# Linear-attention stage of a four-stage model with transposed value products, separate denominators and a rearranged order of work, and output weights centred ahead of time

### What is the reference?

```python
q = elu(x @ Wq) + 1;  k = elu(x @ Wk) + 1;  v = x @ Wv      # 16 heads of 64
def step(carry, qkv_t):                                      # over the tokens of one sequence
    S = S + jnp.einsum('bhd,bhe->bhde', k_t, v_t)
    z = z + k_t
    num = jnp.einsum('bhd,bhde->bhe', q_t, S)
    den = jnp.einsum('bhd,bhd->bh', q_t, z) + 1e-6
    return (S, z), num / den[..., None]
y = y.reshape(b, t, 16 * 64) @ Wo

x = layernorm(x + L0_attn(x))     # stage 0: decaying attention, 16 heads of 8, gated
x = layernorm(x + L0_ffn(x))      # stage 1: 32 experts, routed, and a shared one
x = layernorm(x + L1_attn(x))     # stage 2: the one above
x = layernorm(x + L1_ffn(x))      # stage 3: 16 experts, routed, and a shared one
```

### What was edited?

In stage 2 the value products are turned round. `num` now has the state or the values as the stationary operand (64 columns of it) and the queries or scores as the moving one (128 columns), and writes the output already transposed, the heads of a pair in two banks and the two pairs of a unit on the lower and upper 64 partitions. So `yT` is gone. The denominators have a unit of their own, `den`, with 4 stationary columns for each product, at four partition offsets. VectorE takes the reciprocal, the rows go to DRAM and come back spread over 64 partitions each (two DMAs behind one another), and VectorE multiplies the numerator, copied from PSUM by ScalarE, with them. `U` computes for each head only its own 64 rows, and VectorE adds it from PSUM directly. The keys' copies move from VectorE to ScalarE. The `q` projections of the next group, which now has a second set of query buffers, and the scores of the next chunk stand between the units of this one. The steps of the tail are tied to named units.

The output weights of stages 1 to 3 have the mean over the output features subtracted once, on VectorE, in stages 0, 1 and 2; the steps `mean` and `c` of those layer norms (a 128x512 product on TensorE and a subtraction on VectorE for each group) are gone. The groups 2 to 5 of stages 0 and 2 are written out instead of looped.

```diff
-PARTS = {"q": 1, "kv": 4, "kT": 2, "sc": 4, "num": 3, "U": 3, "yT": 2}
+PARTS = {"kv": 4, "kT": 2, "sc": 4, "num": 4, "den": 1, "U": 2}
-    for c in range(NC):
-        order.append(("sc", c))
-        order.append(("U", c))
-        if c:
-            order.append(("yT", c - 1))
-        if c + 1 < NC:
-            order.append(("kT", c + 1))
-        order.append(("num", c))
-        if c + 2 < NC:
-            order.append(("kv", c + 2))
-    order.append(("yT", NC - 1))
+    for c in range(NC):
+        a, b, d = (nexts[3 * c + k:3 * c + k + 1] for k in range(3))
+        order += parts("num", c, 0) + parts("sc", c + 1, 0, 1) + parts("num", c, 1) + a
+        order += parts("num", c, 2) + parts("sc", c + 1, 2, 3) + parts("num", c, 3) + parts("den", c) + b
+        order += parts("U", c, 0) + parts("kv", c + 2, 0) + parts("U", c, 1) + parts("kv", c + 2, 1) + d
+        order += parts("kv", c + 2, 2, 3) + parts("kT", c + 2)
...
-    (("h1", 2), ("d0", 6), ("h2", 0), ("d1", 1), ("d2", 2), ("r", 3), ("mean", 0.5), ("c", 1), ("sq", 1),
-     ("var", 2), ("ve", 0), ("pow", 1.5), ("bc", 5), ("xo", 0)),
+    (("h1", 2), ("d0", 6), ("h2", 0), ("d1", 1), ("d2", 2), ("r", 3), ("sq", 1),
+     ("var", 2), ("ve", 0), ("pow", 1.5), ("bc", 6), ("xo", 0)),
...
-        with eng.Fori(0, (NG - 4) // 2) as b:
-            main(stage, b * 2 + 2, 0, hooked(stage, stage, b * 2 + 1, 1))
-            main(stage, b * 2 + 3, 1, hooked(stage, stage, b * 2 + 2, 0))
+        if stage % 2 == 0:
+            for g in range(2, NG - 2):
+                main(stage, g, g % 2, hooked(stage, stage, g - 1, 1 - g % 2))
+        else:
+            with eng.Fori(0, (NG - 4) // 2) as b:
+                main(stage, b * 2 + 2, 0, hooked(stage, stage, b * 2 + 1, 1))
+                main(stage, b * 2 + 3, 1, hooked(stage, stage, b * 2 + 2, 0))
...
+            def spread_denominators(g, c):
+                n, turn = g * NC + c, g * 2 + c // 2
+                wait_apart(sp, c_den, 2 * n + 2, passed_sp)
+                wait(sp, d_rb[c % 2], 32 * turn)
+                sp.dma_start(den_rows[c % 2].rearrange("q r h t -> (q r h) t"), rden[:, c % 2, :])\
+                  .then_inc(d_den[c % 2], 16)
+                wait_apart(sp, d_den[c % 2], 16 * (turn + 1), passed_sp)
+                wait(sp, c_yT, 2 * (n - 1))
+                for i in range(2):
+                    src = den_rows[c % 2, :, i:i + 1, :, :].rearrange("q i h t -> i q h t")
+                    sp.dma_start(rb[64 * i:64 * i + 64, c % 2, :, :, :], src.to_broadcast([64, 4, 2, CH]))\
+                      .then_inc(d_rb[c % 2], 16)
...
-                            pe.matmul(bank[4 + m][:, o_:o_ + 2 * W], q2[:, p, c * CH:(c + 1) * CH],
-                                      S2[:, p, :], start=True, stop=False)
-                            for h in range(2):
-                                last = pe.matmul(bank[4 + m][:, o_ + h * W:o_ + (h + 1) * W],
-                                                 probs[:, c % 2, 2 * p + h, :], v2[:, c % 2, 2 * p + h, :],
-                                                 start=False, stop=(h == 1))
+                    for i in range(2):
+                        for h in range(2):
+                            rows = slice(64 * h, 64 * h + 64)
+                            pe.matmul(bank[4 + h][64 * i:64 * i + 64, o_], S2[rows, 2 * m + i, 0:D2],
+                                      q2[mine][2 * m + i][rows, t0], start=True, stop=False)
...
+                    for h in range(2):
+                        for i in range(2):
+                            head = 2 * (2 * m + i) + h
+                            last = pe.matmul(bank[4 + h][64 * i:64 * i + 64, o_], v2[:, c % 2, head, 0:D2],
+                                             probs[:, c % 2, head, :], start=False, stop=True)
+                elif step == "den":
+                    for i in range(2):
+                        for q in range(4):
+                            pe.matmul(b[32 * q:32 * q + 4, 0:CH], S2[:, 2 * q + i, D2:VW], q2[mine][2 * q + i][:, t0],
+                                      start=(i == 0), stop=False)
+                        for h in range(2):
+                            for q in range(4):
+                                head = 2 * (2 * q + i) + h
+                                last = pe.matmul(b[32 * q:32 * q + 4, 0:CH], v2[:, c % 2, head, D2:VW],
+                                                 probs[:, c % 2, head, :], start=False, stop=(i == 1 and h == 1))
+                    last.then_inc(c_filled, 1)
-                            last = pe.matmul(b[:, o_:o_ + 2 * W], k2[:, c % 2, p * P:(p + 1) * P],
-                                             v2[:, c % 2, 2 * p:2 * p + 2, :], start=True, stop=True)
+                    for t in range(4):
+                        for h in range(2):
+                            head = 2 * (4 * m + t) + h
+                            last = pe.matmul(b[64 * h:64 * h + 64, t * VW:(t + 1) * VW],
+                                             k2[:, c % 2, head * D2:(head + 1) * D2], v2[:, c % 2, head, :],
+                                             start=True, stop=True)
...
+            def divide(g, c, k):
+                n = g * NC + c
+                if k == 0:
+                    dve.wait_ge(c_yn, 2 * n + 2)
+                    dve.wait_ge(d_rb[c % 2], 32 * (g * 2 + c // 2 + 1))
...
+                dve.tensor_tensor(yT2[:, 4 * k:4 * k + 4, c * CH:(c + 1) * CH],
+                                  yn[:, c % 2, quads, :, :].rearrange("p q h t -> p (q h) t"),
+                                  rb[:, c % 2, quads, :, :].rearrange("p q h t -> p (q h) t"),
+                                  ALU.mult).then_inc(c_yT, 1)
+                if step == "num" and c and m in (1, 2):
+                    divide(g, c - 1, m - 1)
...
+                    dve.tensor_scalar(den2[:, :], b[:, 0:CH], 1e-6, None, ALU.add).then_inc(c_den, 1)
+                    dve.reciprocal(rden[:, c % 2, :], den2[:, :]).then_inc(c_den, 1)
...
+            def centre(w, n, done):
+                mean = w_mean[:, 0:n]
+                dve.tensor_reduce(mean, w, AX.X, ALU.add).then_inc(centre_step, 1)
+                dve.wait_ge(centre_step, 2 * done + 1)
+                dve.tensor_scalar(mean, mean, 1.0 / E, None, ALU.mult).then_inc(centre_step, 1)
+                dve.wait_ge(centre_step, 2 * done + 2)
+                dve.tensor_tensor(w, w, mean[:, :, None].to_broadcast([P, n, E]), ALU.subtract).then_inc(centred, 1)
```

More of the change, by code:

```diff
@@ L39 @@
 H2, D2 = 16, 64
+VW = D2 + 4
 PAIRS = H2 // 2
@@ L98, with parts, loop2 @@
[L98 to L102, removed]
+PARTS = {"kv": 4, "kT": 2, "sc": 4, "num": 4, "den": 1, "U": 2}
+def parts(step, c, *only):
+    return [(step, c, m) for m in (only or range(PARTS[step]))]
+FIRST2 = [("q", p, 0) for p in range(PAIRS)] + parts("kv", 0) + parts("kv", 1, 0, 1) + parts("kT", 0)
+FIRST2 += parts("kv", 1, 2, 3) + parts("sc", 0) + parts("kT", 1)
+def loop2():
+    nexts = [("q", p, 0) for p in range(PAIRS)]
+    order = []
+    for c in range(NC):
+        a, b, d = (nexts[3 * c + k:3 * c + k + 1] for k in range(3))
[3 more added lines that the diff above has]
+        order += parts("kv", c + 2, 2, 3) + parts("kT", c + 2)
+    return order
@@ new lines @@
+LOOP2 = loop2()
+LAST2 = [u for u in LOOP2 if u[0] != "q" and u[1] < NC]
+LISTS2 = {"first": FIRST2, "loop": LOOP2, "last": LAST2}
+RING_JOBS = {k: [u for u in units if u[0] != "num"] for k, units in LISTS2.items()}
+PLACE = {k: {u: j for j, u in enumerate(jobs)} for k, jobs in RING_JOBS.items()}
+FEATURE = {k: {u: j for j, u in enumerate(u for u in units if u[0] == "q" or u[0] == "kv" and u[2] < 2)}
+           for k, units in LISTS2.items()}
+assert all(len(jobs) % RING == 0 for jobs in RING_JOBS.values())
@@ new lines, in job_at, with feature_at, list_of, four_before @@
+def job_at(kind, g, unit):
+    j = PLACE[kind][unit]
+    return j if kind == "first" else g * len(RING_JOBS["loop"]) + (len(RING_JOBS["first"]) + j)
+def feature_at(kind, g, unit):
+    j = FEATURE[kind][unit]
+    return j if kind == "first" else g * len(FEATURE["loop"]) + (len(FEATURE["first"]) + j)
+def list_of(g):
+    return "last" if isinstance(g, int) and g == NG - 1 else "loop"
+def four_before(kind, g, unit):
+    k = PLACE[kind][unit] - RING
+    if k >= 0:
+        return kind, g, RING_JOBS[kind][k]
+    if kind == "first":
+        return None
+    if isinstance(g, int) and g == 0:
+        return "first", 0, RING_JOBS["first"][k]
+    return "loop", g - 1, RING_JOBS["loop"][k]
@@ L104, with emptied @@
+def emptied(kind, g, unit):
+    step, c, m = unit
+    if step == "q" or step == "kv" and m < 2:
+        return "er", feature_at(kind, g, unit) + 1
+    if step == "kv":
+        return "v", g * 8 + (2 * c + m - 1)
+    if step == "den":
+        return "den", g * 8 + (2 * c + 1)
+    if step == "sc":
+        return "mask", g * 16 + (4 * c + m + 1)
+    return {"kT": "kT", "U": "add"}[step], g * 8 + (2 * c + m + 1)
```

(151 more changed lines are left out.)

356 lines of the change are left out of this document (157 added, 199 removed), and 5 rows, old and new, of the table TAIL.

### What did one profiled run look like?

How to read it: one execution, slowest core, us unless ns; L and a number is a source line. 1 busy time by engine, 2 the same in 40 slices (tenths; PEclk the granted TensorE clock), 3 DMA queues, 4 the chain that set the end, 5 groups by cost and what they waited for, 6 DMA issues and landing times.

```text
span 1598.0 us, 25811 instructions
## 1 busy us (share of the span) xinstructions
PE 1491.2 (93%) x8816; PEld 1165.8 (73%) x8816; DVE 977.9 (61%) x2358; ACT 599.9 (38%) x1115; POOL 393.3 (25%) x385
## 2 busy tenths in 40 slices
PE   8999899998899999997999989888999999889997
PEld 5666576766577777775978787868787878657775
DVE  4666666666755555555667565747575757475553
ACT  2111110114444444445343434343434343344443
POOL 2211111122455555551000000000000000145654
PEclk9999999999999999999999999999999999899999
DMA  7000000000000000001000000000000000000000
GB/s 270 1 1 1 1 0 0 1 1 0 1 1 1 1 0 0 1 1 45 1 1 1 1 2 1 2 2 1 1 2 1 1 1 1 1 1 14 14 14 14
DMA packets 3938, 16.10 MB, mean 10 GB/s; under 512 B 1544, under 2 KB 1552, under 8 KB 3088
## 3 DMA queue, kind: packets, MB, share of 16 engines
q1 hardware_dynamic: 3824, 14.63, 2.5%
HBM read 12.53 MB, written 2.10 MB: 9 GB/s over the span
## 4 chain that ended last, share of the span: by engine, by line
PE 75%; DVE 14%; issue 6%; ACT 3%; POOL 1%; DVEq 0%; DMA 0%; POOLq 0%; ACTq 0%; SPq 0%
PE bank L454 10%; PE bank L456 10%; PE bank L455 10%; PE bank L517 6%; PE bank L641 5%; PE bank L497 5%; PE bank L649 4%; PE bank L706 4%; PE bank L638 4%; PE bank L567 3%; PE bank L676 2%; PE bank L622 2%; PE bank L656 2%; PE bank L670 2%; PE bank L715 1%
## 5 line engine op out<-in xcount | busy, mean ns | idle before, releaser
L1014 DVE TENSOR_TENSOR ft<-fs,bank 128x512 f32<-128x512 f32 x192 | 132.0, 688 | 182.8 <-PE bank L456 175.7
L1259 POOL TENSOR_TENSOR h_lo<-y_or_h,h_hi 128x512 fp32r<-128x512 f32 x144 | 185.8, 1293 | 198.9 <-ACT h_hi L766 198.9
L840 ACT ACTIVATE fs<-bank 128x512 f32<-128x512 f32 x208 | 124.5, 598 | 261.7 <-PE bank L456 261.7
L454 PE MATMUL bank<-x_hi,w_hi 128*128 128x512 f32 x480 | 209.6, 437 | 7.1 <-issue 3.0
L456 PE MATMUL bank<-x_hi,w_lo 128*128 128x512 f32 x480 | 191.7, 399 | 0.0
L455 PE MATMUL bank<-x_lo,w_hi 128*128 128x512 f32 x480 | 190.7, 397 | 0.0
L641 PE MATMUL bank<-v,probs 128*128 128x65 f32 x1024 | 142.3, 262 | 0.0
L1326 POOL TENSOR_TENSOR rstd<-var,minus_half 128x4 f32<-128x4 f32 x32 | 32.5, 1017 | 427.1 <-DVE var L1221 427.1
L641 PEld LDWEIGHTS bank<-v,probs 128*128 128x128 f32 x1024 | 134.7, 192 | 0.0
L850 ACT ACTIVATE fs<-bank 128x512 f32<-128x512 f32 x128 | 78.7, 615 | 143.5 <-PE bank L456 142.9
L517 PE MATMUL bank<-probs,arena 128*128 128x128 f32 x1024 | 123.5, 276 | 0.7 <-DVE probs L960 0.7
(11 more groups left out here) (157 smaller groups left out, 2881.8 us busy)
## 6 DMA issues: line engine op xcount, KB each, us to landing
w_ffn<-in_w SPq DMA_DIRECT2D x1, 3264.0 KB, 22.4
XT<-in_x SPq DMA_DIRECT2D x1, 2048.0 KB, 11.0
out<-XT SPq DMA_DIRECT2D x8, 256.0 KB, 2.0
w_ffn<-in_w SPq DMA_DIRECT2D x1, 1728.0 KB, 7.1
w<-in_w SPq DMA_DIRECT2D x1, 1536.0 KB, 7.8
w<-in_sel SPq DMA_DIRECT2D x1, 1152.0 KB, 15.6
cst<-in_cst SPq DMA_DIRECT2D x1, 1024.0 KB, 6.6
w2o<-in_w2o SPq DMA_DIRECT2D x1, 512.0 KB, 7.7
```

Of the source, the lines that this page charges most:

```text
L454: pe.matmul(out_, w, x, start=start, stop=False)
L840: act.activation(fs[:, s % 2, :], bank[s % 2][:, :], ACT.Silu).then_inc(f_s[i], 1)
L1014: dve.tensor_tensor(dst, fs[:, s % 2, :], bank[2 + s % 2][:, :], ALU.mult).then_inc(f_t[i], 1)
L1259: pool.tensor_tensor(h_lo[:, s % 3, :], fh[s % 3], h_hi[:, s % 3, :].bitcast(F32), ALU.subtract).then_inc(f_hl[i], 1)
```

### How long did it take before?

| what | value |
| --- | --- |
| median time (range) | 1596.91 us (1596.76 to 1597.52) |
| the profiled execution, its own time and its span | 1599.8 us, 1598.0 us |
| mean granted clock of TensorE | 0.976 |
| busy over the span: TensorE, VectorE, ScalarE, GpSimd | 1491.2, 977.9, 599.9, 393.3 us |
| chain that ended last | TensorE 75%, VectorE 14%, issue 6%, ScalarE 3% |
| 960 to 1120 us, two groups of stage 2: TensorE, VectorE, ScalarE busy | 145.22, 99.94, 62.01 us of 160 |
| 400 to 700 us, stage 1: TensorE, VectorE, ScalarE busy | 293.15, 175.89, 143.94 us of 300 |
| longest piece of "issue" in the chain between 1000 and 1100 us | 2.31 us at 1048.02 us |

### What happened to the run time?

Faster: a run takes 5.1% less time than it did.

The kernel took 1515.57 us (1514.82 to 1518.66) where the one before took 1597.22 us in the same session: 81.65 us less, a ratio of 0.9489 with a 95% interval of 0.9473 to 0.9506. The profiled execution took 1515.39 us, its span 1513.4 us, at a mean granted clock of 0.983.

A forecast was written before the change was run, and what follows sets the result against it. TensorE was taken to bound stage 2, busy for 145 of 160 us in two groups. The terms 26 + 16 + 22 + 10 - 6 gave 68 us less, so 1529 us, with a range of 1490 to 1577.

The forecast's parts named there:

- New numerators, denominators and state: Stage 2, TensorE's list: narrow products share the array, 7.7 us a chunk instead of 8.5; 26 us saved over 32 chunks.
- Interleaving: Stage 2: of some 6 us in which TensorE idles in each group, 2 are won back; 16 us saved.
- A mean product: Layer norms, 24 groups: centred weights take 1.05 us each off TensorE, if centring fits VectorE's idle time; 22 us saved.
- Loops written out: Hardware loops of stages 0 and 2: about 2 us saved at each of six back edges; 10 us.
- The round trip of the denominators through DRAM: Stage 2: two DMAs take some 7 us, closely within the 8 or so until VectorE needs them; 6 us charged.
- The other side: Stage 2: narrow products don't share the array, round trip stalls VectorE; 1720 us at worst, 1640 if half true; slower 0.12.

### Why was the prediction right, and where its terms were not?

The forecast was 1529 us with 1490 to 1577 as its range; 1515.57 us was measured. The direction, the range and the ground of it, that TensorE's in-order list sets the time of stage 2, were right: TensorE is busy for 69.0 of the 70.5 us that a group of 512 tokens takes there now. Going from the kernel before to the one after in three steps, each timed on the chip, gives the causes. The hardware loops of stages 0 and 2 written out: 26.4 us less. Centred output weights, without the mean products: 13.5 us less. The new products of stage 2 with their order, tail positions and round trip: 41.7 us less. This last part is the main cause of the outcome, and TensorE's sharing of its array among narrow products is what makes it a gain: with the same products reordered so that those of one partition offset follow one another, the kernel took 1605.81 us in its one run, 90 us more than the changed kernel and 8 more than the kernel before. That the sum came within 14 us is in part luck: 16 us were forecast for an interleaving that gave 3.8, and they stood in for part of what the products and the loops were forecast too low.

- **New numerators, denominators and state for 7.7 us a chunk of 128 tokens, where the old products took 8.5: 0.8 less, 26 us.** Right in mechanism, too small in size. From start to start the new ones take 3.88 + 1.42 + 1.26 = 6.56 us. The old ones took 8.12 us: the 8.5 counted the state's part and the transposes by their lengths, which overlap the next unit. That is 1.56 us less a chunk, 50 us over 32 chunks. The denominators' 48 instructions of four columns cost 30 ns each, not 42; behind one another at the same offset they cost 107 ns. By the Trainium skill, page "TensorE: Matmul & The Clock Gate", section "Part 3: Packing small matmuls — row/col tiling", three matmuls of 32 columns in distinct column groups run 2.38 times as fast as one after another. The traces agree in kind: with four offsets in turn the denominators take 1.42 us, one offset after another 4.04 us, 2.8 times as long.
- **Interleaving wins back 2 us of idle time in each of the eight groups, 16 us.** This step failed in its cause. With the units of a chunk back in blocks the kernel took 1519.97 us, 3.8 us more, and a group of stage 2 the same 70.5 us, though TensorE idled for 2.9 us of it instead of 1.5. TensorE's idle time did fall, from 6 to 9 us in a group to 1.5. Part of that is the loops: with them written out and the weights centred, the old list idled for 4.4 us in a group. The rest came with the new list, in which VectorE has less to do (43 us busy in a group instead of 52) and the queries are projected a group ahead; neither was tried alone. By these sums it isn't what made the groups short: at full clock the old list took 76.5 us and the new one 70.4, 6.1 us less, and the products alone account for 4 x 1.56 = 6.2 us. The 3 us of idle time won back went into other units of the list; why is open. Other groups of the old list had a stretch at half clock as well and took 78.2 us.
- **A mean product of 1.05 us gone from 24 groups, 22 us.** The sum came out, the place didn't. (24 times 1.05 is 25; why 22 were charged isn't said.) The products put back cost 24.1 us in the new kernel, of them 19.3 in stage 2, where three more steps had to move, and 4.4 in stages 1 and 3 together; in the old list their removal is worth 13.5 us. Stage 1's groups got about 0.8 us shorter (41.8 to 41.0 us), but stage 3's looped groups 0.4 us longer (23.3 to 23.7 us), in the old kernel with centred weights as in the new one. Why a group of stage 3 grows with less work was not tried; the spacing of its tail steps changed at the same time.
- **Loops written out, 2 us at six back edges, 10 us.** This step failed. It is 26.4 us in the old kernel and 37.2 us in the new one. The price was read from one piece of 2.31 us; but a stage of eight groups with two iterations has one jump back, not three. What it costs in stage 2 of the new list is a pause of TensorE of 5.68 us and 6.8 us at half clock from 1032 us on. Its group, which has another such stretch ahead of the jump, takes 84 us; the other looped groups, with dearer waits, take 71 to 74 us instead of 70.5. By the Trainium skill, page "Runtime: NRT & Kernel Launch", section "Instruction fetch mechanics", a taken branch whose target isn't loaded has to fetch it by DMA before it goes on. The traces agree with that: the queues that the profile calls instruction queues carried four packets in 5 us at the pause and none in the next 5, where a whole written-out group of 70.5 us has 8 to 10. No run took the fetch away and left the jump, so that the fetch causes the pause is read from the traces and not shown by a run.
- **The round trip of the denominators through DRAM stalls little inside the groups, 6 us charged.** The cost is about 10 us, and it lies elsewhere. Store and spread take 1.5 and 5.4 us to land, and VectorE waits 13.9 us for them in all, in 9 of 64 multiplications, 10.4 us of it in two of the last chunks; inside the groups no wait of TensorE is put down to it. The cost is at the end of stage 2, where nothing is left to do meanwhile. The chain of waits of the kernel after (start us, us, what):

```profile
1278.58 0.96 DVE rden L1209
1279.57 1.52 DMA den_rows<-rden
1281.10 0.58 SPq L537
1281.73 5.90 DMA arena<-den_rows
1287.72 1.30 DVE arena L1175 x2
1289.07 0.80 PE bank L566
```

From the last reciprocal to TensorE's next product 10.5 us pass, TensorE idle for 9.85 of them, and it starts stage 3 at a granted clock of 0.50 (1281.5 to 1295 us). The longest wait of the kernel before at that place was 2.6 us. Eight groups about 7 us shorter (77.4 to 70.4 us, the mean of two to that of four) would make 56 us, by estimate; with this end 10 us longer that is 46 us, and 46.6 us is what stage 2 gained over the old list with loops written out and weights centred. The round trip was not taken out by itself, so this is read from the trace alone.

- **The other side: narrow products don't share the array, 1640 to 1720 us.** The condition was the right one to watch. Where the denominators' and the state's were kept from sharing, the time was 1605.81 us, less than was feared: a chunk's products then took 3.88 + 4.04 + 1.84 = 9.8 us, not 13.5, since the numerators went on at 60 ns an instruction instead of 107; the loops saved 26 to 37 us and not 10.

### What carries over to other kernels?

A product with few stationary columns isn't dear on TensorE if its neighbours in the list write to other partition offsets (here 30 ns an instruction with four offsets in turn, 107 ns with one): order such products so that the offset changes from one to the next, and read the cost from start to start. A hardware loop around a list that keeps TensorE busy is to be priced by its jump back, by the clock after it and by the waits against registers inside it, in each stage by itself; the price was 26 us with the old list and 37 us with the new one. When a change is a bundle, time its parts from both ends: here they sum to other numbers in the old list than in the new.

### What did the runs show of the hardware?

The granted clock fell after pauses of TensorE and came back while it worked. In stage 2 before, TensorE waited 3.47 us for VectorE's masks until 1021.99 us. The windows before, in and after that stretch:

```profile
1015.00:1021.00 6.00, 3.38 (x38) 2.61 (x36) 5.22 (x11) 2.82 (x6) 1.26 (x1) 0.98 0.00 0
1021.00:1027.00 6.00, 5.01 (x23) 5.01 (x24) 3.67 (x10) 1.66 (x4) 0.00 (x0) 0.50 0.02 5
1028.00:1034.00 6.00, 6.00 (x57) 5.95 (x55) 3.12 (x8) 0.76 (x2) 0.00 (x0) 1.00 0.00 0
```

And in the kernel after with the loops put back, around the jump:

```profile
1026.00:1032.00 6.00, 2.04 (x13) 1.37 (x11) 0.97 (x2) 3.48 (x7) 1.26 (x1) 1.00 0.34 91
1033.00:1039.00 6.00, 5.04 (x48) 3.85 (x48) 1.25 (x3) 0.00 (x0) 0.00 (x0) 0.50 0.02 4
1040.00:1046.00 6.00, 6.00 (x103) 4.38 (x102) 3.41 (x6) 2.45 (x5) 0.00 (x0) 1.00 0.02 4
```

Between 741 and 1372 us the kernel before had seven stretches at 1.2 GHz of 3.4 or 6.8 us, 34 us in all, which at half speed cost up to 17 us; the changed kernel had none between 722 and 1271 us, and 2.4 GHz throughout. With nothing but the loops written out, the kernel before had 17 us of them between 741 and 1345 us. So part of what loops and waits cost before was paid in clock and not in the wait itself. With narrow products behind one another the clock stayed full as well, TensorE busy for 81.4 of 81.6 us in a group: a full clock says that TensorE is busy, not that it is used well.
